# Turning attention probabilities with VectorE blocks and DMAs instead of TensorE, in a perceiver layer

### What is the reference?

```python
def _L0_xattn_ref(hidden_states, encoder_hidden_states, Wq, Wk, Wv, Wo, gq, gk):
    q = (hidden_states @ Wq).reshape(B, Sq, H, D)          # Sq 128, H 16, D 128
    k = (encoder_hidden_states @ Wk).reshape(B, Skv, H, D) # Skv 2048, context 128 wide
    v = (encoder_hidden_states @ Wv).reshape(B, Skv, H, D)
    q = rmsnorm(q, gq)
    k = rmsnorm(k, gk)
    scores = jnp.einsum('bqhd,bkhd->bhqk', q, k) * scale
    attn = jax.nn.softmax(scores, axis=-1)
    out = jnp.einsum('bhqk,bkhd->bqhd', attn, v)
    out = out.reshape(B, Sq, H * D)
    return out @ Wo

# x is 1x128x256
x = x + _L0_xattn_ref(_layernorm(x), ctx_1024, ...)
x = x + _L0_attn_ref(_layernorm(x), ...)   # begins with a layer norm of its own, then gated products
x = x + _L0_ffn_ref(_layernorm(x), ...)    # router, top 4 of 16 experts, all experts computed
```

### What was edited?

The probabilities are no longer turned by TensorE. VectorE turns each head's chunk of 512 keys in 32x32 blocks, and 16 DMAs for each half of a group (32 partitions by 4 KB each, 128 in all) move the blocks to their partitions. The key order inside a tile follows from the strided views. The context product becomes one fp32 product of 512 columns per key tile, without halves, so GpSimd's split of the context goes as well. Probabilities live in two buffers of one head, the norm rows in three. Context products start five slots behind the group's scores instead of two. In groups 2 and 3 one head's odd-tile statistics go from VectorE to ScalarE. Of the double layer norm, both scalings are taken from one statistic, with gamma scaled once by (1 + EPS)^-0.5. Some weights are loaded later.

```diff
-    PT = 3
+    RB = 3
+    QB = 32
+    NQ = 4
+    KQ = KT // NQ
+    KH = KT // 2
+    NB = P // QB
-    C_AT = S_AT + UNITS + 2
+    C_LAG = 5
+    T_LAG = 6
+    C_AT = S_AT + UNITS + C_LAG
-    WARM = (5, 3, 3)
+    WARM = (5, 1, 3)
-    prob = [at(f"prob{i}", [T, GH, NKEY], 64 + 32 * i) for i in range(2)]
-    rbc = [at(f"rbc{i}", [P, NKEY], 128 + 8 * i) for i in range(2)]
+    prob = [at(f"prob{i}", [T, NKEY], kb) for i, kb in enumerate((8, 152))]
+    blocks = [at(f"blocks{i}", [P, NB, KH, GH, QB], kb) for i, kb in enumerate((64, 80, 160))]
+    pT = at("pT", [P, NB, KT, GH, QB], 96)
+    rbc = [at(f"rbc{i}", [P, NKEY], 128 + 8 * i) for i in range(RB)]
...
+        def norm_row(eng, h):
+            eng.wait_ge(rows_out, 16 * (h // GH + 1))
+            if h >= RB:
+                eng.wait_ge(sr_done, NC * (h - RB + 1))
+            eng.dma_start(rbc[h % RB][:, :], rk_rows[h:h + 1, :].to_broadcast([P, NKEY])).then_inc(rbc_ld[h % RB], 16)
+
+        def probs_across(eng, g, n, pieces):
+            eng.wait_ge(blocks_turned, NQ * (GH * g + GH - 1) + 2 * n + 2)
+            if g > 0:
+                eng.wait_ge(c_done, KT * (g - 1) + KH * (n + 1))
+            src = blocks[(2 * g + n) % 3]
+            for b in pieces:
+                for a in range(NB):
+                    eng.dma_start(pT[QB * b:QB * b + QB, a, KH * n:KH * n + KH, :, :],
+                                  src[QB * a:QB * a + QB, b, :, :, :]).then_inc(pT_ld[n], 16)
...  (SyncE)
+            for g in range(G):
+                if g > 0:
+                    probs_across(sp, g - 1, 0, range(NB))
+                    probs_across(sp, g - 1, 1, range(NB // 2))
+                if g < G - 1:
+                    norm_rows(g + 1)
+                    for h in (GH * (g + 1), GH * (g + 1) + 1):
+                        norm_row(sp, h)
+                if g > 0:
+                    probs_across(sp, g - 1, 1, range(NB // 2, NB))
+            for n in range(2):
+                probs_across(sp, G - 1, n, range(NB // 2))
             sp.wait_ge(sr_done, H * NC)
             load_experts(sp, 0)
             load_experts(sp, 1)
-            sp.wait_ge(t_done, 3 * KT)
+            for n in range(2):
+                sp.wait_ge(pT_ld[n], PT_INC * G)
+            sp.dma_start(w_out_sb[:, :, :], W_out.rearrange("(a p) e -> p a e", p=P)).then_inc(ld_wout, 16)
...
-            sp.wait_ge(t_done, G * KT + 1)
+            sp.wait_ge(c_done, G * KT)
             load_experts(sp, 2)
...  (TensorE; turn_probs is gone)
             def times_ctx(m):
                 g, kt = m // KT, m % KT
...
-                    nc.tensor.matmul(dst, ctx_hi[:, kt, :], hi, start=(kt == 0), stop=False)
-                    nc.tensor.matmul(dst, ctx_lo[:, kt, :], hi, start=False, stop=False)
-                    last = nc.tensor.matmul(dst, ctx_hi[:, kt, :], lo, start=False,
-                                            stop=(kt == KT - 1 and n == len(parts) - 1))
-                last.then_inc(c_done, 1)
+                if kt % KH == 0:
+                    pe.wait_ge(pT_ld[kt // KH], PT_INC * (g + 1))
+                nc.tensor.matmul(c_bank(g)[:, :], ctx_sb[:, kt, :], pT[:, :, kt, :, :].rearrange("p a j q -> p a (j q)"),
+                                 start=(kt == 0), stop=(kt == KT - 1)).then_inc(c_done, 1)
...  (ScalarE; the copies into pT_hi are gone)
+                    if half == 0 and su > 0 and su % 2 == 0 and su < G * UNITS:
+                        h = su // 2 - 1
+                        exp_head(h)
+                        if h + RB < H and (h + RB < GH or (h + RB) % GH >= 2):
+                            norm_row(act, h + RB)
+                if su == G * UNITS + EXP_PARTS // 2:
+                    for n in range(2):
+                        probs_across(act, G - 1, n, range(NB // 2, NB))
...
+                    if heads_in(g) < GH:
+                        act.wait_ge(k_bn, k + 1)
+                    for j in range(heads_in(g), GH):
+                        kj = k_home(KT * g + t + 1)[:, D * j:D * j + D]
+                        last = nc.scalar.activation(kj, kj, ACT.Square, accum_out=ssq[:, g, j, t + 1:t + 2])
...  (VectorE; the subtractions into pT_lo are gone)
+            def blocks_of(h, n):
+                g, j = h // GH, h % GH
+                dve.wait_ge(p_ready, h + 1 + (n if h == H - 1 else 0))
+                i = 2 * g + n // 2
+                if j == 0 and n % 2 == 0 and i >= 3:
+                    dve.wait_ge(pT_ld[(i - 3) % 2], PT_INC * ((i - 3) // 2 + 1))
+                dst = blocks[i % 3][:, :, KQ * (n % 2):KQ * (n % 2) + KQ, j, :].rearrange("p b t q -> p t b q")
+                src = prob[h % 2][:, BANK * n:BANK * n + BANK].rearrange("p (t b k) -> p t b k", t=KQ, b=NB)
+                nc.vector.transpose(dst, src).then_inc(blocks_turned, 1)
...
-                for j in range(GH):
+                for j in range(heads_in(g)):
                     last = nc.vector.bn_stats(...)
...
                     if 0 <= su < G * UNITS:
                         scaled_scores(su, half)
+                    at_half = 2 * su + half - T_LAG
+                    if 0 <= at_half < NQ * H:
+                        blocks_of(at_half // NQ, at_half % NQ)
...
-            ln_stats(1, x1[:, :])
+            ln_stats(x1[:, :])
+            with_eps(1, EPS * EPS / (1.0 + EPS))
+            with_eps(0, EPS)
             dve.wait_ge(rstd_ready, 2)
-            normed(y1[:, :], x1[:, :]).then_inc(ln_ready, 1)
-            dve.wait_ge(ln_ready, 2)
-            ln_stats(2, y1[:, :])
-            dve.wait_ge(rstd_ready, 3)
-            normed(xn2[:, :], y1[:, :]).then_inc(ln_ready, 1)
+            normed(xn2[:, :], x1[:, :], 1).then_inc(ln_ready, 1)
```

More of the change, by code:

```diff
@@ L171, in perceiver_layer @@
     mv = tiny("mv", [T, 2])
-    rstd = tiny("rstd", [T, 1])
+    rstd = tiny("rstd", [T, 2])
+    dt_c = tiny("dt_c", [P, DI // P])
+    var = tiny("var", [T, 2])
     mhalf = tiny("mhalf", [P, 1])
@@ L200, in c_bank @@
     def c_bank(g):
[L202 removed]
+        return (bank[7], bank[6], bank[7], bank[4])[g]
     q_bank = [bank[4], bank[5]]
@@ L234, in k_home, with heads_in @@
         return k_bank[n % 4 if n < 2 * EARLY else n % 2]
-    def norm_bank(g):
-        return q_bank[1] if g < 2 else k_bank[0]
+    norm_bank = q_bank[1]
+    def heads_in(g):
+        return GH if g < 2 else GH - 1
     def k_before(n):
@@ L266, in perceiver_layer @@
         "k_done", "k_sq", "k_bn", "rk_ready", "rk_turned", "rkT_ready", "rows_out"))
-    rbc_ld = [sem(f"rbc_ld{i}") for i in range(2)]
-    var_ready, rstd_ready, ln_ready = map(sem, ("var_ready", "rstd_ready", "ln_ready"))
+    rbc_ld = [sem(f"rbc_ld{i}") for i in range(RB)]
+    pT_ld = [sem(f"pT_ld{i}") for i in range(2)]
+    var_ready, rstd_ready = sem("var_ready"), sem("rstd_ready")
+    ln_ready, gamma_ready = sem("ln_ready"), sem("gamma_ready")
     q_done, q_sq, q_norm, u_done = map(sem, ("q_done", "q_sq", "q_norm", "u_done"))
     s_done, sr_done, nmax_ready, p_ready = map(sem, ("s_done", "sr_done", "nmax_ready", "p_ready"))
-    t_done, hi_done, lo_done, c_done, oT_ready = map(sem, (
-        "t_done", "hi_done", "lo_done", "c_done", "oT_ready"))
+    blocks_turned, c_done, oT_ready = map(sem, ("blocks_turned", "c_done", "oT_ready"))
     vo_done, voT_ready, y_done, y_added = map(sem, ("vo_done", "voT_ready", "y_done", "y_added"))
@@ L317, in w_in_turned, with inv_root @@
             return pre_bank[(WIN0 + n) % 2][:, :].rearrange("p (j a e) -> p a j e", j=2, a=2)
-        CTX_V = 4
-        def rstd_of(pool, n):
+        PT_INC = 16 * NB * NB
+        def inv_root(pool, n, i):
+            if n == 0:
+                pool.wait_ge(mhalf_made, 1)
             pool.wait_ge(var_ready, n + 1)
-            pool.tensor_tensor(out=rstd[:, :], in0=mv[:, 1:2], in1=mhalf[0:T, :], op=ALU.pow).then_inc(rstd_ready, 1)
+            pool.tensor_tensor(out=rstd[:, i:i + 1], in0=var[:, i:i + 1], in1=mhalf[0:T, :],
+                               op=ALU.pow).then_inc(rstd_ready, 1)
+        def norm_row(eng, h):
[12 more added lines that the diff above has]
+                                  src[QB * a:QB * a + QB, b, :, :, :]).then_inc(pT_ld[n], 16)
         @block.sync
@@ L345, in _, with norm_rows @@
             sp.dma_start(bias_bc[:, :], expert_bias.rearrange("(a e) -> a e", a=1).to_broadcast([P, E])).then_inc(ld_bias, 16)
-            for g in range(G):
+            def norm_rows(g):
                 sp.wait_ge(rkT_ready, g + 1)
@@ L355, in _ @@
                         sp.dma_start(dt_c[:, n:n + 1], dt[P * n:P * n + P].rearrange("(p a) -> p a", a=1)).then_inc(ld_dt, 16)
[L356 to L359, removed]
-                for j in range(GH):
[L361 to L364, removed]
+            norm_rows(0)
+            for h in range(RB):
+                norm_row(sp, h)
[6 more added lines that the diff above has]
+                    for h in (GH * (g + 1), GH * (g + 1) + 1):
+                        norm_row(sp, h)
+                if g > 0:
```

(85 more changed lines are left out.)

76 lines of the change are left out of this document (24 added, 52 removed).

### What does the profiler show before the change?

The page is one execution under the profiler, slowest core; times in us unless marked ns, Lnnn a source line. Parts: engine busy times, 40 slices in busy tenths (PEclk is TensorE's granted clock), DMA queues, the critical chain, the costliest instruction groups (busy, mean ns, idle before and its releaser), DMA issues.

```text
span 254.8 us, 4109 instructions
## 1 busy us (share of the span) xinstructions
PE 247.0 (97%) x1271; PEld 200.7 (79%) x1271; DVE 178.6 (70%) x485; ACT 162.6 (64%) x497; POOL 37.1 (15%) x109
## 2 busy tenths in 40 slices
PE   6999999999999999999999999999999989999995
PEld 5765768788888888888888888888888655988884
DVE  0875785798887876886866978667558686676631
ACT  3676987677788666556663585657547835876522
POOL 3630274233025000215000000000000100000000
PEclk9999999999999999999999999999999999999999
DMA  6999300844443403413455134059996800000000
GB/s 191 400 378 349 112 0 6 332 166 165 170 168 165 166 15 157 165 40 126 168 150 225 21 147 166 3 156 379 375 350 179 293 3 0 0 0 3 3 0 21
DMA packets 21349, 37.64 MB, mean 148 GB/s; under 512 B 2368, under 2 KB 17744, under 8 KB 18896
## 3 DMA queue, kind: packets, MB, share of 16 engines
q1 hardware_dynamic: 21184, 37.13, 40.6%
q10 hardware_dynamic: 144, 0.26, 0.3%
HBM read 37.12 MB, written 0.26 MB: 147 GB/s over the span
## 4 chain that ended last, share of the span: by engine, by line
PE 87%; POOL 4%; DVE 3%; DMA 2%; issue 2%; ACT 1%; SPq 0%; DVEq 0%; POOLq 0%; ACTq 0%
PE bank L603 11%; PE bank L498 11%; PE bank L500 11%; PE bank L499 11%; PE bank L623 6%; PE bank L621 6%; PE bank L622 6%; PE bank L780 5%; PE bank L540 3%; PE bank L751 3%; PE bank L752 3%; PE bank L753 3%; PE bank L662 2%; DMA ctx_sb<-in_ctx 2%; PE bank L650 1%
## 5 line engine op out<-in xcount | busy, mean ns | idle before, releaser
L901 ACT ACTIVATE pT_hi<-bank 128x512 fp32r<-128x512 f32 x63 | 37.2, 596 | 38.6 <-PE bank L603 38.5
L1156 DVE TENSOR_TENSOR pT_lo<-bank,pT_hi 128x512 fp32r<-128x512 f32 x63 | 43.4, 690 | 24.0 <-ACT pT_hi L901 23.2
L1112 DVE CUSTOM_DVE_ANT_0 prob<-bank,rbc 128x512 f32<-128x512 f32 x64 | 43.2, 685 | 1.6
L920 ACT ACTIVATE bank<-bank 128x128 f32<-128x128 f32 x128 | 34.2, 268 | 13.6 <-PE bank L500 13.2
L603 PE MATMUL bank<-ident,prob 128*128 128x128 f32 x256 | 38.3, 272 | 0.0
L603 PEld LDWEIGHTS bank<-ident,prob 128*128 128x128 f32 x256 | 31.5, 140 | 8.2 <-DVE pT_lo L1156 0.5
L1095 DVE BATCH_NORM_STATS2 bn<-bank 128x6 f32<-128x128 f32 x128 | 28.4, 284 | 11.6 <-PE bank L500 11.6
L621 PE MATMUL bank<-pT_hi,ctx_hi 128*128 128x512 f32 (+1 forms) x65 | 30.5, 470 | 0.0
L853 ACT ACTIVATE prob<-prob,nmax 128x2048 f32<-128x2048 f32 x15 | 30.0, 1999 | 0.0
L498 PE MATMUL bank<-wk_hi,ctxT_hi 128*128 128x512 f32 x64 | 28.0, 438 | 0.0
L498 PE MATMUL bank<-ctxT_hi,u_hi 128*128 128x512 f32 x64 | 25.6, 399 | 0.0
(11 more groups left out here) (171 smaller groups left out, 437.2 us busy)
## 6 DMA issues: line engine op xcount, KB each, us to landing
rbc<-rk_rows SPq DMA_DIRECT2D x16, 1024.0 KB, 4.4
dww<-in_L_ffn_down_proj SPq DMA_DIRECT2D x2, 1792.0 KB, 13.6
guw<-in_L_ffn_gate_proj SPq DMA_DIRECT2D x4, 672.0 KB, 5.7
guw<-in_L_ffn_up_proj SPq DMA_DIRECT2D x4, 672.0 KB, 7.0
wq_sb<-in_L_xattn_Wq SPq DMA_DIRECT2D x1, 2048.0 KB, 10.4
wo<-in_L_xattn_Wo SPq DMA_DIRECT2D x1, 2048.0 KB, 18.8
ctx_sb<-in_ctx SPq DMA_DIRECT2D x4, 256.0 KB, 5.0
wv<-in_L_xattn_Wv SPq DMA_DIRECT2D x1, 1024.0 KB, 13.3
```

What stands on the lines that cost most here:

```text
L901: nc.scalar.activation(pT_hi[:, m % PT, :], t_bank[m % 2][:, :], ACT.Copy).then_inc(hi_done, 1)
L920: last = nc.scalar.activation(kj, kj, ACT.Square, accum_out=ssq[:, g, j, t:t + 1])
L1112: nc.vector.tensor_tensor_reduce(out=prob[g % 2][:, j, c0], in0=s_bank[n % 3][:, :], in1=rbc[h % 2][:, c0], scale=1.0, scalar=-3.0e38, op0 ...
L1156: nc.vector.tensor_tensor(out=pT_lo[:, m % PT, :], in0=t_bank[m % 2][:, :], in1=pT_hi[:, m % PT, :].bitcast(F32), op=ALU.subtract).then_in ...
```

### What were the times without the change?

| what | value |
|---|---|
| time, median of 3 runs | 256.64 us (256.23 to 256.92) |
| the profiled execution | 256.55 us, span 254.8 us |
| PE (TensorE) busy | 247.0 us, 97% |
| DVE (VectorE) busy | 178.6 us, 70% |
| ACT (ScalarE) busy | 162.6 us, 64% |
| POOL (GpSimd) busy | 37.1 us, 15% |
| DMA | 37.64 MB, mean 148 GB/s |
| granted TensorE clock | full in all 40 slices |
| first and last score product on VectorE | 50.0 and 166.9 us |

### Did it help?

The edit cost 15.5% of the run time.

The changed kernel takes 296.55 us (median of 4 runs, 294.78 to 299.14), the kernel before 256.78 us (4 runs, 256.23 to 257.93). The ratio is 1.155, with a 95% interval of 1.1455 to 1.1645: it is slower by 40 us.

The account below looks back on a forecast made before the run. TensorE was taken to bound the kernel from first scores to the end of the context products, with VectorE slower in ten slots. 256.6 - 17 + 9 + 4 - 1.9 = 251 us, range 244 to 260.

Parts of the forecast that it names:

- cheaper context product: Context product per key tile: 1.14 us becomes about 0.87 us, saving 0.27 us on each of 64 tiles, 17 us.
- VectorE as the limit in ten slots: Score slots before context products: VectorE needs about 3.7 us against TensorE's 2.77 us; ten such slots lose 9 us.
- the last group waits for its data: After the last score: 4.2 MB need up to 17 us, TensorE wants the first half after 11; 4 us allowed.
- norms: Tail: one statistic, one root (0.56 us) and one scaling fewer, saving 1.9 us together.
- Inside the stream this fits: During the scores: each group's 4.2 MB, up to 17 us at 240 GB/s, was taken to fit.
- The strongest other way: Transfers and expert weights crowd DMA engines; TensorE waits 4 to 5 us for each of four groups: 262 us; slower 0.23.

### Why was the prediction wrong?

The forecast was 251 us, from 256.6 - 17 (cheaper context product) + 9 (VectorE as the limit in ten slots) + 4 (the last group waits for its data) - 1.9 (norms). It took 296.55 us against 256.78. The terms for the arithmetic held in the main; the one for the transfers did not.

**The main cause: half a group of probabilities is handed over by 16 transfers of 128 KB in 17.6 us, where TensorE would have come for it after 9 us, and TensorE and VectorE both stand still.** With TensorE reading the blocks where VectorE wrote them, without any of the 128 transfers (and with five block buffers in place of three), the kernel takes 243.3 us. The transfers and the waits that hang on them thus cost 53 us. Of the span's difference of 51.1 us, 38.9 us are idle time of TensorE and 12.2 us are the same records taking longer, at half clock behind the gaps.

1. *"Inside the stream this fits"* is the step that failed. It put the wait inside the stream of scores at nothing and allowed 4 us for the last group alone; measured against the kernel without transfers it is 45.7 us in the stage of the scores and 7.0 us behind it. The step took 4.2 MB for a group at 240 GB/s, a rate from a norm row that lands on all partitions. As a mean that fits: the DMA engines are busy for 0.73 of the stage of the scores. But the transfers of a half group can't start before its last head is turned, and TensorE wants them soon after. From the first issue (78.36 us) to the first product (95.99 us) 17.6 us go by. Without the transfers the same turn ends at 80.05 us and TensorE comes to the product at 89.4 us: the slack was 9 us. At 240 GB/s the 2.1 MB of a half would have taken 8.7 us and just fitted. In fact the engines moved 213 GB/s, and 3.7 MB, since a norm row and transfers of the next half were in them too.

2. *The wait was looked for at TensorE alone.* VectorE's turns go to three buffers of half a group, and the fourth half group needs the first buffer back. VectorE stopped for 9.64 us in the first gap and 25.7 us in all, and no score product started between 85.62 and 96.58 us. TensorE waits for the same landings in the same gaps (to 95.99 us in the first), so what the buffer's wait costs by itself isn't shown; a transfer that came in time for TensorE alone could still hold VectorE.

3. *The rate depends on the partitions that a transfer touches.* Each of these reads 32 partitions and writes 32. With the DMA engines full (share 1.04) they moved 215 GB/s. With a quarter as many transfers, each still within 32 partitions, it was 215 GB/s and 297.6 us; with each across all 128 partitions, the same bytes, 392 to 424 GB/s and 268.8 us (one run each). So the narrowness costs some 29 us of the 53, where transfers are few. The Trainium skill ("SBUF — State Buffer", section on Door 1, the DMA port swizzle) says that partitions 0 to 31 reach 8 of 16 ports, with an estimate of 218 GB/s for them and of 436 GB/s for all. The trace agrees with the first at 215 GB/s, and comes near the second, at 392 to 424.

4. *Issuing seems to be a second cost, hidden behind the first.* SyncE takes 0.63 us from one of these transfers to the next, with 128 KB and with 32 KB: 131 KB in 0.63 us is 208 GB/s, nearly the rate at which the full engines moved them anyway. With a quarter of the bytes in all 128 transfers the kernel still took 269.1 us, with engines half busy and 10.4 us of issues in a row; fewer, wide transfers of a quarter of the bytes took 253.9 us. These two differ in number and in width, so the 15 us between them are not shown to be the number's, and with all the bytes a quarter as many narrow transfers gained nothing (297.6 us). The Trainium skill ("DMA: Bandwidth & Descriptors", section "Anatomy of one DMA") puts the sequencer's part of one DMA at about 50 ns and the fixed cost mainly on the completion, on the path where GpSimd issues. The runs here, where SyncE issues, show 0.59 us for each issue and 1.88 us for the landing of a small one.

5. *The clock was not in the sum.* After the gap of 8 us TensorE came back at half of its full 2.4 GHz: three passes at 0.43 us and not 0.23, and the context product of a tile at 2.04 us, not 0.86. Behind a later gap the chain of waits of the changed kernel (start us, us, what) shows both levels; a pass is one record of L519, a tile two of L623:

```profile
187.28 2.05 PE bank L623 x2
189.33 0.43 PE bank L519
...
190.61 1.71 PE bank L623 x2
...
193.38 0.86 PE bank L623 x2
194.24 0.23 PE bank L519
```

Before, TensorE idled for 8 us in the whole span and the granted clock was full in every slice; in the stage of the scores it was 0.86 on the mean now. That goes with the 12.2 us. It is a consequence of the waits and no cause of its own, since without transfers the clock was full again.

6. *The rest of the sum.* Without transfers the change would be worth 13.5 us (12.9 us by the spans of the profiled executions), where the forecast's terms without the 4 us come to 9.9. The context product was right: a tile is one fp32 product of 0.86 us where it was four turns and three passes of 1.14 us, and 64 x 0.27 = 17 us. The loss in the slots where VectorE is the limit was too high: the turn takes 0.70 us but the next operation starts 0.63 us after its start, and two slots take 6.42 us (from 64.31 to 70.73 us in the kernel without transfers), 3.2 each and not 3.7, so ten of them lose 4.4 us and not 9. The norms were too high as well: without transfers the stage after the context takes 58.9 us and 59.5 us before, 0.6 us and not 1.9. The second statistic and root are gone, but ScalarE's copies of the turned output weights (1.21 us) and of an expert's weights (0.84 us) now end last there. 17 - 4.4 + 0.6 = 13.2 us, beside the measured 13.5.

The strongest other way, 262 us with 4 to 5 us of wait for each group because transfers and expert weights crowd the DMA engines, named the right place. What crowded them inside the stream was norm rows and other weights; expert weights came only behind the last score. TensorE's waits for the transfers are 38.3 us, 9.6 for each group, twice as long as that way had them, and the clock wasn't in it.

The chain of waits of the kernel without transfers (start us, us, what) shows point 6: ScalarE's copies stand there, and neither of the two norm passes is on the chain any more.

```profile
189.63 1.21 ACT w_outT L938 x3
190.84 0.84 ACT gu_hi L876
191.68 0.35 ACT x2T L944
```

What is left open: how far more block buffers or a later start of the context would hide the latency with the transfers as they are, what transfers with the right routing but fewer in number would take, and what the order of SyncE's issues costs. The last shows in the trace: the longest gap of the changed kernel, 11.4 us before 163.89 us, and the only long one left with few, wide, small transfers, 5.6 us, both come where the last transfers of a half group were issued behind weights and two norm rows.

### What carries over to other kernels?

A step handed to DMA is to be costed as latency, from the last write of the source to the first use of the target (all issues in a row, plus whatever else is in the engines, plus the landing), and compared with the slack on both sides: the reader's and that of the writer who needs the buffer back. A mean rate that fits a whole stage says nothing of that. A rate read from a transfer over all 128 partitions doesn't hold for one within 32 of them (392 and 215 GB/s here), and where two limits are near each other (issues at 208 GB/s, engines at 215 GB/s) taking away one shows little of the other.

If TensorE is the limit, gaps as long as these (5 to 11 us) are paid more than once: here 38.9 us of idle time brought 12.2 us of slower work behind it.

### What did the runs show of the hardware that was not expected?

- Issuing one transfer of 128 KB takes 0.59 us of SyncE's time (0.63 us from one to the next), and the same with 32 KB.
- DMA engines that are full move 215 GB/s with transfers between 32 partitions and 32 partitions, 242 GB/s if neighbours in the queue go to different quarters, 392 GB/s and more if each spans all 128.
- VectorE's turn of 128 x 512 fp32 in 32x32 blocks, with a strided target, takes 703 ns, as much as a subtraction of that size (690 ns).
